# b_2 written into the accumulation bank by ScalarE instead of a bias product on TensorE

### Which function is being tuned?

```python
edge_index = jnp.stack([src, dst])
x = _layernorm(x + _L0_gnn_ref(x, edge_index, edge_attr_16, ...), axis=-1)   # messages, update, layer norm
x = _layernorm(x + _L1_gnn_ref(x, src, dst, ...), axis=-1)

# _L1_gnn_ref
def sage_conv(h, W_s, W_n, b):
    agg = jax.ops.segment_sum(h[src], dst, num_segments=N) * inv_deg
    return h @ W_s + agg @ W_n + b
h = jax.nn.relu(sage_conv(x, W_self1, W_neigh1, b1))
return sage_conv(h, W_self2, W_neigh2, b2)
```

### What does the change do?

ScalarE, after its relu out of `bank_g(s)`, waits for that relu to be finished (`g_h_read`) and copies an SBUF tile with b_2 in every row (`bias_rows8`, 128x512 f32) into the bank; `g_h_sb` is raised by this copy. `g_o` on TensorE starts with its first real product, which adds onto the bank. VectorE fills `bias_rows8` once; `bias3` is now 256 columns wide, since only `t_o` still uses it. In step 0 ScalarE waits for the tile.

```diff
         bmid = sb("bmid", [96, H], BF16)
-        bias3 = sb("bias3", [96, BANK], BF16)
+        bias3 = sb("bias3", [96, TC * H], BF16)
+        bias_rows8 = sb("bias_rows8", [P, DW])
...
                 pe.wait_ge(g_h_sb, count(s))
-                mm(bank_g(s)[:, :], pick[:, :], bias3[:, :], start=True, stop=False, skip_group_check=True)
+
                 rows_out(bank_g(s), [(g_h[:, s % 2], bd_s2[:, :])], g_o_ps, begin=False)
...
-                mm(ps, pick[:, :], bias3[:, 0:TC * H], start=True, stop=False, skip_group_check=True)
+                mm(ps, pick[:, :], bias3[:, :], start=True, stop=False, skip_group_check=True)
...
             def g_relu(s):
                 wait(act, g_o_ps, count(s - 2))
-                relu(g_h[:, s % 2], bank_g(s)[:, :], b1_c, g_h_ps, g_h_sb, s)
+                act.wait_ge(g_h_ps, count(s))
+                A(g_h[:, s % 2], bank_g(s)[:, :], ACT.Relu, bias=b1_c).then_inc(g_h_read, 1)
+                if s == 0:
+                    act.wait_ge(edge_w_sb, W_READY)
+
+                act.wait_ge(g_h_read, count(s))
+                A(bank_g(s)[:, :], bias_rows8[:, :], ACT.Copy).then_inc(g_h_sb, 1)
...
                 after(V.tensor_copy(brow[:, :], cen[0:96, CB2]))
+                V.tensor_copy(tiles(bias_rows8[:, :]), cen[:, CB2].unsqueeze(1).to_broadcast([P, 8, H]))
...
-                for t in range(8):
+                for t in range(TC):
                     last = V.tensor_copy(bias3[:, t * H:(t + 1) * H], bpart[:, :])
```

More of the change, by code:

```diff
@@ L281, in build_gnn @@
             sem, "f_y_sb f_yT_ps f_yg_sb f_sT_sb f_sc_ps f_sq2 f_var2 f_std2 f_rstd2 f_x1_sb".split())
-        g_xT_ps, g_xT_sb, g_h_ps, g_h_sb, g_o_ps, g_r_sb, g_sq_sb, g_var_sb, g_std_sb, g_rstd_sb, g_out_sb = map(
-            sem, "g_xT_ps g_xT_sb g_h_ps g_h_sb g_o_ps g_r_sb g_sq_sb g_var_sb g_std_sb g_rstd_sb g_out_sb".split())
+        g_xT_ps, g_xT_sb, g_h_ps, g_h_read, g_h_sb, g_o_ps, g_r_sb, g_sq_sb, g_var_sb, g_std_sb, g_rstd_sb, g_out_sb = map(
+            sem, "g_xT_ps g_xT_sb g_h_ps g_h_read g_h_sb g_o_ps g_r_sb g_sq_sb g_var_sb g_std_sb g_rstd_sb g_out_sb".split())
         out_stored = sems("out_stored", 2)
```

### What does the profiler show before the change?

How to read it: one execution, slowest core, us unless ns; L and a number is a source line. 1 busy time by engine, 2 the same in 40 slices (tenths; PEclk the granted TensorE clock), 3 DMA queues, 4 the chain that set the end, 5 groups by cost and what they waited for, 6 DMA issues and landing times.

```text
span 1353.7 us, 27383 instructions
## 1 busy us (share of the span) xinstructions
PE 1297.2 (96%) x9252; PEld 1083.6 (80%) x9252; DVE 1077.4 (80%) x2108; ACT 893.0 (66%) x1815; POOL 950.9 (70%) x992
## 2 busy tenths in 40 slices
PE   6999999999999998899999999999999999999992
PEld 5778778776777786699988998888888888888881
DVE  4877777778677776677787776999999998888883
ACT  2566666666666665566666666777777777777772
POOL 6777777777777770776677652777777777777773
PEclk9899999999999999899999999999999999999997
DMA  5344444445444542577777775767666733333321
GB/s 157 77 118 108 110 108 108 112 103 128 109 97 96 120 106 57 141 192 188 180 195 190 193 187 135 189 178 182 175 170 177 181 93 97 100 102 102 102 88 44
DMA packets 298664, 179.18 MB, mean 132 GB/s; under 512 B 233380, under 2 KB 237806, under 8 KB 298504
## 3 DMA queue, kind: packets, MB, share of 16 engines
q1 hardware_dynamic: 265703, 144.78, 40.2%
q0 software_dynamic: 31424, 30.95, 10.7%
q10 hardware_dynamic: 1396, 1.68, 0.4%
HBM read 120.32 MB, written 60.01 MB: 133 GB/s over the span
## 4 chain that ended last, share of the span: by engine, by line
PE 72%; POOL 15%; issue 6%; DVE 4%; DMA 1%; ACT 1%; ACTq 0%; SPq 0%; POOLq 0%; DVEq 0%
POOL er L637 15%; PE psF L774 14%; PE psE L774 10%; PE psM L774 6%; PE psM L767 5%; PE psF L788 5%; PE psF L767 5%; PE psG L774 4%; PE psG L819 4%; PE psG L767 2%; PE psE L915 2%; PE psM L842 2%; PE psM L915 1%; PE psM L844 1%; PE psM L819 1%
## 5 line engine op out<-in xcount | busy, mean ns | idle before, releaser
L637 POOL DMA_INDIRECT er<-in_x,edges x376 | 362.6, 964 | 114.6 <-issue 113.1
L637 POOL DMA_INDIRECT er<-x_rows,rows x196 | 189.0, 964 | 111.9 <-issue 55.4
L637 POOL DMA_INDIRECT er<-h_rows,rows x196 | 188.1, 960 | 88.0 <-issue 58.8
L719 POOL DMA_INDIRECT out_rows<-held,edges x196 | 193.3, 986 | 67.1 <-issue 66.8
L1469 DVE TENSOR_TENSOR_SCAN psM<-same,psM 64x512 f32<-64x512 f32 x98 | 125.1, 1276 | 10.2 <-DMA inv<-inv_line 4.9
L774 PE MATMUL psM<-bd_c,held 128*128 128x128 f32 x784 | 125.5, 276 | 0.1
L774 PE MATMUL psF<-bd_u,f_U 128*128 128x128 f32 x632 | 122.4, 275 | 0.8 <-ACT f_U L1047 0.8
L774 PE MATMUL psF<-bd_c,f_xT 128*128 128x128 f32 x632 | 122.2, 275 | 0.0
L774 PEld LDWEIGHTS psM<-bd_c,held 128*128 128x128 f32 x784 | 107.6, 193 | 8.0 <-issue 4.1
L1411 DVE TENSOR_REDUCE n_var<-held 128x8 f32<-128x512 f32 x98 | 66.8, 682 | 53.6 <-ACT held L1051 53.1
L1055 ACT ACTIVATE f_std<-f_var,eps_c 128x8 f32<-128x8 f32 x196 | 58.0, 296 | 68.8 <-DVE f_var L1411 68.2
(11 more groups left out here) (238 smaller groups left out, 3624.8 us busy)
## 6 DMA issues: line engine op xcount, KB each, us to landing
xd<-in_x SPq DMA_DIRECT2D x98, 256.0 KB
out_rows<-g_out SPq DMA_DIRECT2D x98, 256.0 KB
held<-src_line SPq DMA_DIRECT2D x49, 256.0 KB, 3.6
x_rows<-held SPq DMA_DIRECT2D x98, 128.0 KB
same<-same_line SPq DMA_DIRECT2D x98, 128.0 KB
inv<-inv_line SPq DMA_DIRECT2D x98, 128.0 KB
h_rows<-late SPq DMA_DIRECT2D x98, 128.0 KB, 2.5
same<-same_line SPq DMA_DIRECT2D x49, 130.0 KB
```

The costliest lines, as they stand in the source:

```text
L637: pool.indirect_dma_start(into, None, table, bass.IndirectOffsetOnAxis(index, 0)).then_inc(s, 16)
L719: pool.indirect_dma_start(out, bass.IndirectOffsetOnAxis(edges[:, SIDX, t:t + 1], 0), held[:, t * H:(t + 1) * H], None, bounds_check=bound ...
```

### What were the times without the change?

| | |
|---|---|
| median of 3 runs | 1356.21 us (1356.14 to 1358.57) |
| the profiled execution: time, span | 1355.34 us, 1353.7 us |
| busy PE / PEld / DVE / ACT / POOL | 96% / 80% / 80% / 66% / 70% |
| bias product of a node step (L825), 98 times | 381 ns from start to end of one |
| ScalarE, 128x512 f32, median of one: copy from the bank (L1035), relu (L1047), square (L1051) | 597, 687, 597 ns |
| chain of waits from 50 to 480 us: GpSimd's gathers, "issue" | 41.8%, 13.2% |
| GpSimd's scatters (L719): count, median of one, first start, last start | 196, 982 ns, 1084.4 us, 1343.6 us |

### Faster or slower?

Change in run time: -0.49%.

The kernel with the change took 1350.49 us (median of 4, 1348.34 to 1352.45) against 1356.89 us: ratio 0.9951, 95% interval 0.9932 to 0.9969. Two later sets of the same kernel gave 0.9969 (0.9957 to 0.9982) and 0.9958 (0.9943 to 0.9974). Over its 13 executions the median is 1351.1 us. The forecast was 1344 us, with 1341 to 1351.

A forecast was written before the change was run, and what follows sets the result against it. It took TensorE to hold the chain from stage 2 on and GpSimd's scatters to bound the end. Their 5.4 us earlier start plus 7.9 us of waits capped the gain at 13.3 us; 12 taken gave 1344 us, between 1341 and 1351.

The forecast's parts named there:

- The slot of the product is 0.22 us, at most 21.9 us in all.: All node steps: TensorE's bias product counts with its 0.22 us slot, not its 381 ns; 98 of them are 21.9 us.
- Nothing comes back in stage 1, where gathers set the pace.: Stage 1: no gain, as GpSimd issues 198 gathers in 250 us and TensorE waits for them.
- Stage 2: 5.4 us, relu and copy just fit.: Stage 2: 24 x 0.22 = 5.4 us back; product 0.86, relu 0.7, copy with wait 0.65 fit into 2.6 us.
- Stage 3: 0.15 us a step, since VectorE is busy 147 of 150 us.: Stage 3: with VectorE so busy, perhaps 0.15 of 0.22 us a step comes back, 25 x 0.15 = 3.8 us.
- The rest: 0.2 us a step: The 31 steps after stage 3, each with ScalarE idle over 1.5 us: 31 x 0.2 = 6.2 us back.
- The last steps lose 0.5 us: The last, serial node steps: a loss of about 0.5 us.
- The node rows are stored about 15 us earlier.: Node row stores: about 15 us earlier, from the gains of stage 2, stage 3 and the rest, less the last steps' loss.
- The end: the scatters run without a pause, so the gain is capped by their start plus 252 us.: Kernel end: 196 x 1.29 = 252 us of scatters from 1084.4 end at 1336.7, 7.9 us before 1344.6.
- so they move by 5.4 us only: GpSimd's scatters start after stage 3's gathers, which run without pause from stage 2's end, so they start 5.4 us earlier.
- The sum of 13.3 us: Cap on the whole gain: 5.4 us from the scatters' earlier start plus 7.9 us from their waits.
- an allowance for small losses: Whole kernel: the cap of 13.3 us was lowered to 12 us for small losses, giving 1344 us.

### Why the time fell short of 1344 us

The main cause of the measured outcome: the change makes the node rows ready about 10 us earlier (the last store was issued at 1336.9 and 1336.7 us before, at 1330.8, 1323.5 and 1327.5 us with the change), but the end belongs to GpSimd, whose 196 scatters run back to back. Before, they waited for node rows near the end, and took 259.2 and 258.5 us in two traces from the first to the last; with the change they wait no longer and take 251.1 to 251.4 us. Only these 7.7 us were to be had, less what the scatters start late. They started 2.3 us later than before on the mean of the traces (1084.4 and 1084.9 us; with the change 1089.6, 1083.6 and 1087.6 us), so 7.7 - 2.3 = 5.4 us remain. Measured were 6.4 us in the first comparison and 5.0 to 5.8 us by the medians of all executions (1351.1 of 13, against 1356.1 to 1356.9 of before in each comparison). Taking 16 scatters out of the changed kernel brought 6.6 us more, which shows that the scatters bind; and making the change only in the 59 later node steps gave 1349.9 us, no worse than making it in all.

Point by point:

- *The slot of the product is 0.22 us, at most 21.9 us in all.* Right. In a kernel that leaves b_2 out of the node steps, with neither product nor copy, the steps of stages 2 and 3 and the rest were 0.22 us shorter.
- *Nothing comes back in stage 1, where gathers set the pace.* Right as to the gain: the last gather starts at 506.2 and 506.9 us before and at 506.3 to 507.6 with the change. It left out that the stage's end could get worse.
- *Stage 2: 5.4 us, relu and copy just fit.* They miss by 0.09 us. Relu 0.72, copy 0.60 and the gaps between put the end of the copy 0.05 us ahead of the first weight load, which would otherwise go in 0.11 us before its product. The sum ran up to the product, but the result is wanted at its weight load. A step fell from 11.27 to 11.13 us, 3.2 us over 24 steps, and in node step 27 TensorE waited 0.6 us for the copy, once.
- *Stage 3: 0.15 us a step, since VectorE is busy 147 of 150 us.* All of it came back: 10.52 to 10.30 us. VectorE's busy share of 98% was not a limit. *The rest: 0.2 us a step* was right (6.82 to 6.63 us). *The last steps lose 0.5 us*: TensorE waited in the last three for the copy, 4.4 us in place of the 2.5 us that it had waited for the relu, so they lost 1.9 us.
- *The node rows are stored about 15 us earlier.* It was 6 to 13 us in three traces of the change. The scatters hid the difference.
- *The end: the scatters run without a pause, so the gain is capped by their start plus 252 us.* Right in mechanism and in size, though the waits lay in two places, 3.6 and 4.5 us, and not before the last four scatters alone: from the first scatter on, the kernel needed 263 us in each of the three traces, with no wait.
- *"so they move by 5.4 us only".* This is the step that failed. The scatters moved by 2.3 us the other way, 7.7 us off. The sum of 13.3 us less 7.7 is 5.6 us, and 5.0 to 6.4 were measured. The forecast itself stood 1.3 us nearer, by an allowance for small losses that named none of this. Of the 7.7 us, 2.2 are the copy's in the usual steps of stage 2 (3.2 in place of 5.4 us came back), 2.6 are stage 3's gathers, and 2.9 come in mostly where stages 1 and 2 meet.

The 2.3 us are a sum of three, as means of the two traces of before and the three of the change. The start of stage 2's gathers moved by +1.0 us. From there to stage 3's first gather it was -1.3 us, where the steps alone would have given -3.2. From there to the first scatter it was +2.6 us (248.2 to 250.8).

The last part is shown. VectorE's g_out takes both its operands from SBUF in these steps, and a gather that starts 0.03 to 0.5 us behind it ends only 1.5 us after VectorE's start, instead of taking 0.94 us. Eight gathers take 10.0 us. With a node step of 10.52 us the two lists drift past each other and meet mostly in every third step, 9 and 10 times in two traces; at 10.3 us, which is eight gathers and one hold of 0.3, they stay together, 19 to 21 times. All eight traces with steps of about 10.3 us, of six kernels, have it (249.8 to 252.5 us to the first scatter), also the one without a copy (250.1 us), and the one with both product and copy and a step of 10.52 us has not (246.4 us). By the Trainium skill, page "GPSIMD Engine Reference", section "Key points", GpSimd shares its SBUF interfaces with VectorE and contends with instructions that have two SBUF inputs. The traces agree: in all eleven, none of 188 gathers that started as closely behind the product that writes g_r, which has one operand in PSUM, was held. In the rest, where g_out reads its first operand from the bank, the 9 to 14 scatters of each trace that started so take 0.98 us like all others, while 8 scatters that met a g_out with both operands in SBUF were held.

The other part, the +1.0 us and the 1.9 us by which -1.3 falls short of -3.2, is 2.9 us on the mean, and between -0.7 and 6.1 us in the three traces. But for the 0.6 us of node step 27 it comes where stages 1 and 2 meet. Put beside the product, the copy alone cost 6 us (1362.6 us), and in the trace 4 us had built up between node steps 9 and 15. TensorE waits there for the other engines and runs partly at half clock. Its timeline in the kernel before and then in the kernel after (start us, us, instruction, idle before it):

```profile
538.03 0.63 PE L767 MATMUL psF<-ident,xd 128*128 128x128 f32 x4 [2.51 <-DVE f_x L1419]
564.44 0.46 PE L774 MATMUL psE<-bd_s,late 128*128 128x128 f32 x2 [2.41 <-DVE q_mean L1542]
```

```profile
511.62 0.33 PE L836 MATMUL psE<-ident,ea 128*128 128x128 f32 x1 [2.02 <-DMA er<-in_x,edges]
541.38 0.63 PE L768 MATMUL psF<-ident,xd 128*128 128x128 f32 x4 [3.35 <-DVE f_x L1427]
568.74 0.46 PE L775 MATMUL psE<-bd_s,late 128*128 128x128 f32 x2 [3.25 <-DVE q_mean L1550]
```

The wait for f_x is 0.84 us longer, the same in all three traces of the change. In the kernel with neither product nor copy it was 2.73 us, and with both 3.13 us, so 0.6 of it is the copy's. Windows of the kernel before and then of the kernel after (the eighth figure is the granted clock; 0.5 is 1.2 GHz, 1.0 is 2.4 GHz):

```profile
508.00:516.00 8.00, 6.17 (x44) 4.65 (x43) 5.14 (x12) 4.06 (x10) 0.00 (x0) 1.00 0.31 85
...
562.00:576.00 14.00, 11.28 (x88) 10.05 (x88) 12.18 (x21) 7.71 (x15) 10.66 (x11) 1.00 0.59 150
```

```profile
508.00:516.00 8.00, 5.99 (x30) 4.36 (x30) 3.76 (x9) 3.14 (x7) 0.57 (x1) 0.79 0.43 107
...
562.00:576.00 14.00, 10.75 (x83) 10.59 (x82) 8.29 (x14) 5.24 (x12) 10.71 (x11) 0.88 0.56 141
```

In the first trace of the change two stretches at half clock fell into dense work, after waits of 2.0 and 3.25 us; by the clock shares they cost at most 1.7 us each, an estimate ((1 - 0.79) x 8 and (1 - 0.88) x 14). In its fastest trace these windows show none. Keeping the product in node steps 12 to 15, or in 0 to 15, with the change in all others, did not bring the medians down (1350.8 and 1350.4 us), so that the copies of those steps make the loss is not shown. What share is the copy's and what the clock's stays open.

### What carries over to other kernels?

When the list of a second engine ends beside the critical one, work out its own earliest end before counting what the critical one saves, and check the start of that list as carefully as its length: here a saving of some 10 us was cut to the 7.7 us of waiting, and a late start took 2.3 of those. A move of work to an idle engine is priced by the point at which its result is wanted, in each stage, down to the weight load ahead of the product. And a shorter step can fall into the rhythm of another engine's list and make each of its meetings a regular one.

### What did the runs show of the hardware?

- A gather of GpSimd took 0.94 us, and a copy or relu of 128x512 f32 by ScalarE 0.60 or 0.69 us. A gather of stage 3 that started 0.03 to 0.5 us after a 128x512 f32 product of VectorE with both operands in SBUF ended 1.49 to 1.50 us after that instruction's start (9 or 10 of 196 gathers before, 17 to 24 at steps near 10.3 us). Scatters were held too, 8 of 8, up to 1.54 or 1.55 us. A like instruction with one operand in PSUM held none of 188 gathers in eleven traces and none of the 9 to 14 scatters in each trace that met it so.
- The same kernel differed by 7 us between executions (1346.67 to 1353.71 us) at mean clocks of 0.98. Its stretches at half clock fell differently in each trace; that they make the difference is not shown. By the Trainium skill, page "TensorE: Matmul & The Clock Gate", section "What's actually happening", the watch on TensorE's activity runs freely of the kernel, so that the moment of a switch varies. The traces agree in so far as the half clock between the stages began 5.1, 3.2 and 2.4 us after the start of TensorE's wait for f_x in three executions of the changed kernel (at 543.1, 537.7 and 538.7 us). The first of them also had it at 512 us, behind a wait of 2.0 us; in the third, a wait of 1.96 us at that place was followed by none.
- ScalarE's copy of an SBUF tile into PSUM started 0.03 us after the relu that it waited for had ended, and ran 0.60 us.
- In dense 128x128 f32 products TensorE's weight loads started 0.11 us ahead of their products. Where a wait let the first load of g_o's start only 0.02 us ahead, these products took 0.98 instead of 0.89 us.
